# A mixture-of-experts tile loop: Silu before the row copy on ScalarE, and all expert numbers loaded into TensorE's registers at once

### What does this kernel compute?

```python
def _L0_ffn_ref(...):
    ...                       # router: two experts for each token, with their gates
    def step(y, p):
        w1, b1, w2, b2, w3, b3, ge = p
        h = jax.nn.silu(xt @ w1 + b1) * (xt @ w2 + b2)
        return (y + ge[:, None] * (h @ w3 + b3), None)
    y, _ = jax.lax.scan(step, jnp.zeros_like(xt), (ew1, eb1, ew2, eb2, ew3, eb3, gate.T))
    ...
```

### What was edited?

Three things change in the program text. TensorE reads the 31 expert numbers by one multi-value load ahead of the loop, in place of one `value_load` at the head of each tile. The matmuls take their register from the list so made. In ScalarE's loop, the Silu of tile t stands ahead of the copy of the rows of tile t+1.

```diff
             pe.wait_ge(tiles_known, 1)
             pe.wait_ge(bias_split, 1)
+            expert_of = nc.values_load_multi_w_load_instructions(expert_i[0:1, 0:TILES], engines=[mybir.EngineType.PE],
+                                                                 min_val=0, max_val=NE - 1)[1]
             turn_rows(0)
-            e_before = None
             for t in range(TILES):
-                e = pe.value_load(expert_i[0:1, t:t + 1], min_val=0, max_val=NE - 1)
-                tile_inner(t, e)
+                tile_inner(t, expert_of[t])
                 if t + 1 < TILES:
                     turn_rows(t + 1)
                 if t > 0:
-                    tile_outer(t - 1, e_before)
+                    tile_outer(t - 1, expert_of[t - 1])
                 turn_h(t)
...
-                e_before = e
-            tile_outer(TILES - 1, e_before)
+            tile_outer(TILES - 1, expert_of[TILES - 1])
...
             rows_out(0)
             for t in range(TILES):
+                tile_silu(t)
                 if t + 1 < TILES:
                     rows_out(t + 1)
-                tile_silu(t)
                 if t > 0:
                     y_out(t - 1)
```

### What does the profiler show before the change?

One profiled execution on the slowest core, in us unless ns is written; L12 is line 12 of the kernel. 1 busy time (PEld: TensorE's weight loads), 2 busy tenths in 40 slices (PEclk: granted clock), 3 DMA queues, 4 the chain that ended last, 5 costly groups with the idle time before them and its releaser, 6 DMA issues.

```text
span 873.3 us, 11407 instructions
## 1 busy us (share of the span) xinstructions
PE 787.4 (90%) x3835; PEld 640.4 (73%) x3835; DVE 581.0 (67%) x976; ACT 309.8 (35%) x891; POOL 306.7 (35%) x294
## 2 busy tenths in 40 slices
PE   3889999999999999999999999999799988888880
PEld 3667887887888888788888888877688755555540
DVE  6879868887886987788688698779744722211115
ACT  2533425433433443443434244343423123232230
POOL 3454224234331532423433163242440224444420
PEclk9889999999999999999999999999987889999995
DMA  8200011010001101101000110100091743333328
GB/s 327 107 35 29 1 73 49 1 73 38 11 4 68 48 0 72 48 0 72 12 36 0 72 48 0 50 25 1 1 379 36 282 163 116 114 110 121 108 75 310
DMA packets 23493, 68.00 MB, mean 78 GB/s; under 512 B 5236, under 2 KB 5364, under 8 KB 21032
## 3 DMA queue, kind: packets, MB, share of 16 engines
q1 hardware_dynamic: 18504, 51.37, 16.1%
q0 software_dynamic: 4960, 16.26, 5.7%
HBM read 53.19 MB, written 14.42 MB: 77 GB/s over the span
## 4 chain that ended last, share of the span: by engine, by line
PE 70%; DVE 19%; issue 5%; ACT 3%; DMA 2%; DVEq 0%; POOL 0%; SPq 0%; ACTq 0%; POOLq 0%
PE bank_ps L536 16%; PE bank_ps L538 16%; PE bank_ps L537 16%; PE bank_ps L665 7%; PE bank_ps L714 4%; PE bank_ps L722 3%; DVE sb_probs L1275 2%; PE bank_ps L649 2%; ACT sb_probs L952 2%; DVE sb_rope_b L1246 2%; DVE sb_rope_b L1245 2%; DVE sb_rope_a L1244 1%; DVE sb_capped L1254 1%; DVE sb_q_t L1217 1%; PE bank_ps L662 1%
## 5 line engine op out<-in xcount | busy, mean ns | idle before, releaser
L952 ACT ACTIVATE sb_probs<-sb_capped,sb_neg_max 128x128 f32<-128x128 f32 x256 | 99.8, 391 | 96.5 <-DVE sb_neg_max L1259 96.5
L1074 POOL TENSOR_TENSOR sb_q_t<-sb_rope_a,sb_rope_b 128x512 f32<-128x512 f32 x64 | 82.4, 1288 | 122.1 <-DVE sb_rope_b L1246 122.1
L536 PE MATMUL bank_ps<-sb_act_hi,sb_wq_lo 128*128 128x512 f32 x288 | 119.7, 415 | 5.7 <-DVE sb_rope_b L1246 5.4
L538 PE MATMUL bank_ps<-sb_act_hi,sb_wq_hi 128*128 128x512 f32 x288 | 115.3, 400 | 0.0
L537 PE MATMUL bank_ps<-sb_act_lo,sb_wq_hi 128*128 128x512 f32 x288 | 115.0, 399 | 0.0
L536 PE MATMUL bank_ps<-sb_wo_hi,sb_o_lo 128*128 128x512 f32 x256 | 101.7, 397 | 2.2 <-DVE sb_o_lo L1287 2.2
L538 PE MATMUL bank_ps<-sb_wo_hi,sb_o_hi 128*128 128x512 f32 x256 | 99.8, 390 | 0.0
L537 PE MATMUL bank_ps<-sb_wo_lo,sb_o_hi 128*128 128x512 f32 x256 | 99.7, 390 | 0.0
L1041 POOL TENSOR_TENSOR sb_wq_lo<-sb_wq_raw,sb_wq_hi 128x512 fp32r<-128x512 f32 x36 | 46.6, 1298 | 110.8 <-ACT sb_wq_hi L871 103.0
L1316 DVE TENSOR_TENSOR sb_rope_a<-bank_ps,sb_rope_a 128x128 f32<-128x128 f32 x31 | 9.0, 292 | 106.4 <-ACT sb_rope_a L925 106.4
L960 ACT CAST sb_o_hi<-bank_ps 128x512 fp32r<-128x512 f32 x64 | 37.6, 588 | 116.3 <-PE bank_ps L538 116.3
(11 more groups left out here) (207 smaller groups left out, 1630.4 us busy)
## 6 DMA issues: line engine op xcount, KB each, us to landing
sb_wq_raw<-wq SPq DMA_DIRECT2D x8, 1024.0 KB, 4.9
sb_wo_raw<-wo SPq DMA_DIRECT2D x8, 1024.0 KB, 4.8
sb_w_all<-w SPq DMA_DIRECT2D x16, 512.0 KB, 7.6
sb_wkv_raw<-wkv SPq DMA_DIRECT2D x8, 512.0 KB, 5.6
sb_w_all<-w SPq DMA_DIRECT2D x16, 256.0 KB, 9.7
xn_d<-sb_q_t SPq DMA_DIRECT2D x16, 256.0 KB
sb_w_all<-y_d SPq DMA_DIRECT2D x8, 512.0 KB, 6.9
sb_acc<-x SPq DMA_DIRECT2D x2, 1024.0 KB, 9.1
```

What stands on the lines that cost most here:

```text
L536: pe.matmul(out_ap, st_lo, mv_hi, start=first, stop=False)
L538: return pe.matmul(out_ap, st_hi, mv_hi, start=False, stop=last)
L952: ins = nc.scalar.activation(probs[:, s % 2, j, :], capped[:, s % 2, j, :], ACT.Exp, bias=neg_max[:, s % 2, j:j + 1], scale=1.0, accum_out ...
L1074: nc.gpsimd.tensor_tensor(dst, rope_a[:, part, :], rope_b[:, part, :], ALU.add).then_inc(roped, 1)
```

### How fast was the old version?

| what | value |
|---|---|
| time, median of three runs | 874.54 us (874.15 to 877.02) |
| the profiled execution: its time, its span | 875.07 us, 873.3 us |
| TensorE (PE) busy over the span | 787.4 us, 90% |
| VectorE (DVE), ScalarE (ACT), GpSimd (POOL) busy | 67%, 35%, 35% |
| chain that ended last: PE, DVE, issue | 70%, 19%, 5% |
| granted TensorE clock over the span | 0.962 |

### What did the forecast say?

TensorE was taken to set the tile loop's pace, at 85% busy. A gain of 0.77 us times 31 tiles, 24 us, less about 1 us for the long load, gave 874.5 - 23 = 851.5 us, between 844.5 and 861.

### Did it help?

The kernel now needs 2.8% less time.

The kernel with the change takes 849.75 us (median of four runs, 847.53 to 851.46) against 874.35 us before (also of four runs; the 874.54 above is the median of the first three): a ratio of 0.9715, 95% interval 0.9681 to 0.975. It is faster by 24.6 us.

A forecast was written before the change was run, and what follows sets the result against it.

The forecast's parts named there:

- two stops in each tile: TensorE in the tile loop: stands still 0.32 us ahead of the transpose of h, 0.41 us ahead of the next bias matmul.
- 0.77 us a tile, 24 us in all: Tile loop: both stops go, 0.73 us, plus matmul overlap, less semaphore waits and address arithmetic; 0.77 us times 31 tiles.
- overlap, which the prediction had at 0.1 to 0.2 us: TensorE in the tile loop: back to back, matmuls also overlap in the records, which may give 0.1 to 0.2 us more.
- 0.1 for semaphore waits and addresses: TensorE in the tile loop: semaphore waits and the arithmetic on addresses keep about 0.1 us of the gain.
- The one load costs about 1 us: Ahead of the first tile: the one long load stands on the path and takes about 1 us off the gain.
- The case set beside the forecast: Tile loop: if both overlap fully, the time is near 845 us; no chance of its own given.
- If the second stop, the 0.41 us, stays: Ahead of the next bias matmul: only the first stop's gain remains, about 0.45 us a tile, 14 us, giving 860.5 us.
- Slower, if 31 live registers cost moves: Nine expert matmuls a tile: extra moves of 0.1 us each, 0.9 us against 0.73, about 880 us; chance of slower 0.04.

### Why was the prediction right, and where it was not?

The main cause of the measured outcome is the Silu's place: behind the row copy it kept TensorE waiting in each tile, and that wait also put the read of the expert's number on the path. With the Silu ahead of the row copy and nothing else changed, the kernel took 845.69 us, 0.9665 of the time before (0.9629 to 0.9701); with the load ahead of the loop alone it took 868.01 us, 0.9919 (0.9892 to 0.9946).

*TensorE sets the pace of the loop, and two stops in each tile are what can be won (0.32 us ahead of the transpose of h, which hangs on the Silu, and 0.41 us ahead of the next tile's bias matmul, where the expert's number is read): right.* With both gone TensorE was busy for 40.00 of 40 us, and a tile took 3.64 us in place of 4.64.

*0.77 us a tile, 24 us in all: right in its mechanism, too small.* It was 1.00 us in a plain tile. The two stops were 0.32 + 0.41 = 0.73 us. The rest is overlap, which the prediction had at 0.1 to 0.2 us, less 0.1 for semaphore waits and addresses. No idle time was left in TensorE's rows of such a tile, so that 0.1 did not show, and the recorded spans of consecutive matmuls overlapped by 0.39 us a tile before and by 0.62 after, 0.23 us more, while the sum of the spans fell by 0.03. The Trainium skill, "Perfetto Trace Analysis", section "Tensor Engine Instruction (MATMUL, LD_WEIGHTS)", says that a matmul's end in the profile is estimated from its size; the trace agrees so far as 0.15 to 0.17 us of the larger groups' spans lie over the next one. Over the whole loop, from the first tile's transposes to the last tile's bias matmul, 28.2 us were won (144.15 to 115.97), and not 30 times 1.00: eight tiles with one more matmul, which had fitted into the stops, went only from 4.63 to 4.77 us down to 3.87 to 3.88.

*The one load costs about 1 us: wrong in size.* No row of the kernel before stood behind that 1 us. TensorE stood for 9.46 us ahead of the first tile. The load brings 62 tests of range with it, two for each number, and all of them stand on the path at once. With the tests left out the kernel took 843.32 us, so they cost 6.4 us. They cost less than the 9.46 us because TensorE would have waited there for the first gathered rows anyway: without the tests it got there about as early and waited 4.25 us for them. With the tests 5.33 us of issue came after the rows had landed.

These two errors worked against each other: 28.2 us won in the loop in place of 24, and 6.4 us lost to the load in place of 1. That the forecast of 851.5 us was only 1.75 us off was luck, with two terms each off by 4 us or more. (28.2 - 6.4 makes 21.8 and not the 24.6 us measured; the difference lies within the scatter of the first tile's start, which in the executions without a tested load ahead of the loop lay between 697.69 and 701.59 us.) The case set beside the forecast, near 845 us if both stops overlap fully, is about what came without the range tests: 843.32 us.

*If the second stop, the 0.41 us, stays, the first alone is worth 0.45 us a tile and the time is 860.5 us: the Silu alone did not come out so.* With the reads left in each tile it gave 0.93 us a tile and 845.69 us, as the second stop went with the first. The step that failed was to take the stop of 0.41 us for a price of the read of the expert's number, which only the load ahead of the loop would take away. From the weight load of the transpose of h to that of the next bias matmul it was 0.71 us before and 0.70 us with the Silu first; but with the Silu first 0.43 us of it passed while the outer product still ran. The read was costly only as it stood behind the wait for h. Moved ahead of that wait, with the Silu still late, it cost nothing: 4.18 us a tile, as without any read in the loop. The Trainium skill, "Perfetto Trace Analysis", section "Sequencer Loop", tells the two kinds of instruction apart: those for the engine are pushed into its queue, and control instructions the sequencer starts to execute itself, in microcode. If the read and its tests count among the latter (an inference, as no row shows them), the 0.43 us that pass beside the outer product agree with it.

*Slower, if 31 live registers cost moves at each of nine expert matmuls: did not come.* The nine was miscounted: a tile has five such matmul instructions in the kernel, four inner and one outer, which show as ten records (x8 and x2). At 0.1 us for each of five it would have been 0.5 us, less than the stops. The tiles ran at 3.64 us with the 31 registers and, with one number read in each tile without tests, at 3.64 us too.

So the load ahead of the loop, one of the two halves of the change, brought nothing on top of the other. It won 0.07 us in a plain tile, and lost 6.4 us at the entry. By the medians the full change is 4 us slower than the Silu's move alone (849.75 against 845.69 us); the intervals of their ratios overlap, so this sign rests on the traces and on a second pair. In the traces the first tile starts at 705.61 in place of 699.63 us, and from there to the last tile's bias matmul the loop is only 1.13 us shorter (115.97 against 117.10). In the pair both kernels have the Silu late and take 4.18 us a tile: with the load ahead of the loop the time is 868.01 us, with each number read in its tile, but ahead of the wait for h, 860.58 us (0.9846, 0.9807 to 0.9885, an interval apart from the load's).

Left open is how much of the load's cost is the load's own beside the wait for the rows, and how the 0.41 us of the kernel before divide into the read and its two tests: a late Silu with untested reads was not tried.

### What carries over to other kernels?

In an engine's fixed order, put the operation that another engine waits for ahead of one that only has to be done in time: here ScalarE had the Silu's input 0.96 us before it started on it, because a row copy stood in front that itself waited. A stop marked "issue" behind a wait, which is time in which the engine waits for nothing that the profile shows, need not be a price of its own: ask whether it would vanish if the wait ended earlier, before adding it up beside the wait. And when small reads are gathered into one in front of a loop, everything that comes with each (here two range tests a number) is gathered too, at a place where nothing hides it.

### What was not expected of the hardware?

The range tests are not free on TensorE's stream: with 62 of them TensorE stood for 9.46 us, without them for 4.25 us, and that for a DMA. That makes at least 0.08 us a test (an estimate: (9.46 - 4.25) / 62); it can be more, as the stream may have begun on them beside the last matmuls ahead of the loop. None of them shows as busy time; they appear only as "issue" in front of the next matmul.
